# Widening the routed feed-forward's products to 128 rows and 128 columns of TensorE's array

**Profiler page.** One profiled execution on the slowest core, in us unless ns is written; L12 is line 12 of the kernel. 1 busy time (PEld: TensorE's weight loads), 2 busy tenths in 40 slices (PEclk: granted clock), 3 DMA queues, 4 the chain that ended last, 5 costly groups with the idle time before them and its releaser, 6 DMA issues.

```text
span 3369.3 us, 43119 instructions
## 1 busy us (share of the span) xinstructions
PE 2305.6 (68%) x11313; PEld 1675.8 (50%) x11314; DVE 1941.7 (58%) x5172; ACT 917.7 (27%) x2375; POOL 1611.3 (48%) x1673
## 2 busy tenths in 40 slices
PE   2775477777755777676689999825677767753394
PEld 1464255554544554454467777614555545533262
DVE  6654677777764544455434444368677777776232
ACT  0330122221234554545334434302122222101020
POOL 0004377777517777773265565000677777500303
PEclk8887678888887888888589999967788887875555
DMA  4213244444324444442212222051444444302233
GB/s 116 73 42 84 74 126 131 131 135 129 98 74 125 132 134 133 131 130 64 82 43 51 59 57 45 24 181 68 117 130 131 131 129 128 95 0 51 77 100 111
DMA packets 175390, 326.23 MB, mean 97 GB/s; under 512 B 36838, under 2 KB 116889, under 8 KB 175027
## 3 DMA queue, kind: packets, MB, share of 16 engines
q0 software_dynamic: 75360, 188.47, 21.1%
q1 hardware_dynamic: 99924, 136.46, 13.1%
HBM read 279.26 MB, written 45.54 MB: 96 GB/s over the span
## 4 chain that ended last, share of the span: by engine, by line
PE 46%; DVE 24%; issue 10%; POOL 10%; DMA 4%; ACT 3%; DVEq 2%; SPq 1%; POOLq 0%; ACTq 0%
PE PS L2030 17%; POOL arena L683 8%; PE PS L1942 6%; PE PS L1954 5%; DVE arena L1065 4%; PE PS L1845 3%; PE PS L1911 3%; DVE arena L1086 2%; PE PS L2229 2%; PE PS L2223 2%; DMA arena<-tab,idx 1%; DVE MA L733 1%; PE PS L1932 1%; DVE keys L756 1%; DVE X L1168 1%
## 5 line engine op out<-in xcount | busy, mean ns | idle before, releaser
L683 POOL DMA_INDIRECT arena<-tab,idx x1608 | 1556.2, 968 | 1362.8 <-issue 765.6
L2030 PE MATMUL PS<-arena,oneh 128*128 128x272 f32 (+1 forms) x3216 | 975.1, 459 | 173.3 <-DVE arena L1065 82.8
L2030 PEld LDWEIGHTS PS<-arena,oneh 128*128 128x128 f32 x3216 | 689.9, 234 | 404.5 <-DVE arena L1065 123.7
L1086 DVE TENSOR_TENSOR arena<-arena,PS 128x272 f32 (+1 forms) x804 | 315.4, 392 | 203.1 <-PE PS L2030 99.9
L1065 DVE TENSOR_TENSOR arena<-arena,PS 128x512 f32<-128x512 f32 (+1 forms) x584 | 296.6, 560 | 34.1 <-DVE MX L733 8.8
L1539 ACT ACTIVATE oneh<-PS 128x1024 f32<-128x1024 bf16 x204 | 208.8, 1023 | 335.7 <-PE PS L1973 335.7
L1845 PE MATMUL PS<-ident,arena 128*128 128x128 f32 (+2 forms) x447 | 95.8, 370 | 264.8 <-DVEq L730 127.0
L733 DVE TENSOR_TENSOR_SCAN MA<-flN,sS 128x128 f32<-128x128 bf16 x102 | 43.4, 425 | 342.5 <-ACT sS L1539 342.5
L1942 PE MATMUL PS<-arena 128*128 128x320 f32 x640 | 220.2, 468 | 20.0 <-ACT arena L1556 18.6
L1845 PEld LDWEIGHTS PS<-ident,arena 128*128 128x128 f32 (+2 forms) x447 | 78.2, 196 | 287.8 <-issue 160.5
L1954 PE MATMUL PS<-arena 128*128 128x256 f32 x800 | 202.9, 399 | 22.8 <-DVE arena L1162 22.8
(11 more groups left out here) (351 smaller groups left out, 3089.9 us busy)
## 6 DMA issues: line engine op xcount, KB each, us to landing
onehT<-rel_rows_m SPq DMA_DIRECT2D x84, 512.0 KB, 4.0
arena<-tab,idx POOLq DMA_INDIRECT x1608
y_units<-arena SPq DMA_DIRECT2D x20, 640.0 KB, 5.6
arena<-y_units SPq DMA_DIRECT2D x5, 2560.0 KB, 12.9
tab<-arena SPq DMA_DIRECT2D x15, 660.0 KB, 3.4
onehT<-rel_rows_f SPq DMA_DIRECT2D x18, 512.0 KB, 4.4
xs<-arena SPq DMA_DIRECT2D x1, 7168.0 KB, 38.6
arena<-xs SPq DMA_DIRECT2D x14, 512.0 KB, 4.0
```

Of the source, the lines that this page charges most:

```text
L683: pool.indirect_dma_start(out=R[:, j, u, 0:c + 8], out_offset=None, in_=tab[g], in_offset=bass.IndirectOffsetOnAxis(ap=idx[:, j, u:u + 1], ...
L1086: tt(a, a, b, ALU.add).then_inc(S("step_done"), 1)
L2030: ins = mm(to, oneh[:, u // G, u % G, :], R[:, j, u, 0:c + 16], start=(u % 2 == 0), stop=(u % 2 == 1))
```

**Timings so far.**

| what | value |
|---|---|
| median of 3 runs | 3368.53 us (3365.84 to 3369.44) |
| the profiled execution's own time, its span | 3371.08 us, 3369.3 us |
| granted TensorE clock, mean of the span | 0.794 |
| first product of the hidden features starts | 3173.0 us |
| last product of the result starts | 3318.5 us |
| load of four tiles (512 KB), issue to landing | 4.0 us |

**Computes.**

```python
B, K, D = (512, 16, 256)
E = 32
H = int(D * 0.25)          # 64 hidden features
# for each row x (256 features) and its chosen expert e:
#   y = relu(x @ W1[e] + b1[e]) @ W2[e] + b2[e]     W1[e]: 256 x 64, W2[e]: 64 x 256
```

**Change tried.** The product of the hidden features takes 128 columns of W1, the expert's 64 and the next 64 that follow in memory, and fills 128 partitions of PSUM; the ReLU still reads only the first 64. For this the slice of W1 is copied by two instructions of 128 elements in place of one of 2x64. The product of the result contracts over 128 rows: rows 65 to 127 of the hidden features and of W2 are zero. GpSimd zeroes those rows of W2, and the sync engine waits for that before it loads the bias row and the small router weights. VectorE zeroes the rows of the hidden features once.

```diff
-        W2x = arena[0:65, 6800:6800 + EXP1 * C]
+        W2x = arena[:, 6800:6800 + EXP1 * C]
+        W1w = (arena[:, 15000:17112], arena[:, 17048:19160])
...
-        w1s = R3[:, 4608:4864].rearrange("p (b k f) -> p b k f", b=2, k=2)
-        hs = R3[0:65, 4864:5120].rearrange("p (b n) -> p b n", b=2)
+        w1s = R3[:, 4608:5120].rearrange("p (b k f) -> p b k f", b=2, k=2)
+        hs = R3[:, 5120:5376].rearrange("p (b n) -> p b n", b=2)
...
+            sp.wait_ge(S("w2_zero"), 1)
             load(W2x[64:65, :], A["L1_ffn_b2"].rearrange("e c -> (e c)").unsqueeze(0), "ld_moe1")
...
+            pool.wait_ge(S("fin_done"), 4)
+            pool.memset(W2x[64:P, :], 0.0).then_inc(S("w2_zero"), 1)
...
+            L(v.memset(hs[64:P, :, :], 0.0))
             L(v.memset(hs[64:65, :, :], 1.0))
...
-                copy(w1s[:, b, :, :], W1x[:, :, bass.ds(at_, F1)]).then_inc(S("w1_ready"), 1)
+                for h in range(2):
+                    copy(w1s[:, b, h, :], W1w[h][:, bass.ds(at_, 2 * F1)]).then_inc(S("w1_ready"), 1)
...
-                pe.wait_ge(S("w1_ready"), n + 1)
+                pe.wait_ge(S("w1_ready"), (n + 1) * 2)
...
-                    ins = mm(bank(2 + b)[0:64, 0:P], w1s[:, b, h, :], xsT[:, b, h, :], start=(h == 0), stop=(h == 1))
+                    ins = mm(bank(2 + b)[:, 0:P], w1s[:, b, h, :], xsT[:, b, h, :], start=(h == 0), stop=(h == 1))
```

**After the run.** Faster: a run takes 2.3% less time than it did.

The changed kernel takes 3294.05 us, median of 4 runs, against 3368.99 us for the kernel before, median of 4: a ratio of 0.9766, 95% interval 0.9737 to 0.9795. The profiled execution took 3294.21 us with a span of 3292.5 us, 76.8 us less than the span before.

A forecast was written before the change was run, and what follows sets the result against it. The prediction took the tile loop to be bound by TensorE at the low clock: 3368.5 us less 62 saved in the loop plus 4 for the zeroing of W2, about 3311 us, between 3298 and 3345.

The forecast's parts named there:

- That the clock would rise: Tile loop: filling the array in all products lifts TensorE's clock from 1.2 to 2.4 GHz some microseconds in.
- That a tile would take 1.45 us: Tile loop: 2.62 us a tile falls to about 1.31 if all scales with the clock; 1.45 was taken.
- the forecast 1.45, 84 and 3311 us: 1.45 us a tile; 84 us for 56 tiles plus 3 us at the low clock; 3311 us for the kernel.
- An allowance of 0.14 us a tile because ScalarE comes close: Tile loop: ScalarE's ReLU and two copies make 0.96 us a tile, plus gaps, so 1.45 was taken over 1.31.
- 4 us for the zeroing of W2: Ahead of the loop: GpSimd's zeroing delays the router's weights, which the chain waits for; 4 us allowed, priced by no row.
- 62 us saved in the loop: Tile loop: 84 us, 62 us less than before, all of the saving on the path.
- That the clock might stay low with wider loads costing 21 us: Tile loop: clock stays 0.50, weight loads grow from 219 to 314 ns, up to 21 us; about 3390 us, slower 0.13.

**Why the prediction had the mechanism right and the size wrong.**

The main cause of the 75 us is TensorE's clock in the tile loop, worth 51 to 64 of the loop's 78.0 us. It stood at 0.50 (1.2 GHz) through the loop of before and stands at 1.00 (2.4 GHz) from 5.5 us after the loop's first transpose in the loop of after, because the products now fill the array. A second cause, worth the other 14 to 27 us, came with it: the gaps around the products on 64 columns are gone. The loop went from 146.7 to 68.7 us, and everything outside it moved by about 1 us.

- **That the clock would rise: right.** The prediction read a TensorE that was busy for 30.00 of 30 us at 0.50 as a sign that busy time does not earn the upper level, and the part of the array in use as the difference. With 65 rows in both products (which leaves out 63 of each 128 rows of the first one's sum), no gaps and the engine busy 10.00 of 10 us, the clock stayed at 0.50 and the kernel took 3340.04 us. With all of the array filled and a small product on 64 columns added to each tile, which makes a gap as long as those of before, it was 1.00, and 3304.59 us. With the narrow products kept and two useless full products added to each tile it was 1.00 as well, and the loop became shorter, 130.4 us in place of 146.7. It did not take the whole change: with the columns alone filled, or the rows alone, the clock rose to 1.00 too (3292.3 and 3307.55 us).
- The Trainium skill, page "TensorE: Matmul & The Clock Gate", section "What's actually happening", says that the throttled level is the default and that activity releases it. The loop of after agrees, with 0.50 at first and 1.00 later. The page speaks of how busy the engine has been; the busy time of a profile is not a measure of that, by the 10.00 of 10 us at 0.50.
- **That a tile would take 1.45 us: wrong, and this is the step that failed.** It was built from half of 2.62 us, 1.31, and an allowance for ScalarE. Measured is 1.10 us at the full clock, and 1.23 as the mean of the loop, with the first tiles and about 0.8 us lost every eight tiles at the turn of the loop. Of the 2.62 us, 0.48 were gaps at the changes between the full-width transposes and results and the 64-column products: at the same low clock the full shapes take 2.14 us a tile. Half of that is 1.07, and a tile takes nearly that. The profile of before showed them, as 18.4 us of idle time ahead of the weight loads of each of the two products, 0.33 us a tile each, put down to "issue" (together 0.66 us, more than the 0.48 us that came back). With the rows widened and the 64 columns kept, the gaps stayed: 1.42 us a tile at the full clock, 83.0 us for the loop and 3307.55 us in all. That is near the forecast 1.45, 84 and 3311 us, but by luck: the gaps there, which did not halve either, stand where the forecast had ScalarE.
- The Trainium skill, page "TensorEngine Tiling (Array Packing)", section "Key Properties", says that changing the tiling mode drains TensorE. The trace agrees for 64 columns, 0.32 us a tile at the full clock; 65 rows made no gap.
- **An allowance of 0.14 us a tile because ScalarE comes close: not needed.** The two copies took 0.50 us together as a pair and the ReLU 0.36, 0.86 us a tile, and TensorE remained the bound, busy for 9.58 of 10 us.
- **4 us for the zeroing of W2: wrong, it cost nothing that shows.** GpSimd zeroed the rows in 6.9 us (1.08 of them before 3052 us, 5.84 after), while the sync engine was still issuing the large weight loads. The router's weights, which the chain waits for, landed at 3065.55 + 10.44 = 3075.99 us, against 3064.80 + 11.15 = 3075.95 before. The 1.5 us by which the loop starts later are not shown to be its doing: with the same zeroing, the loop's first product started anywhere from 3166.8 to 3179.4 us in the runs with other shapes.
- **How the sum came out.** Forecast were 62 us saved in the loop and 4 lost ahead of it; measured are 78.0 saved and 1.5 lost. The time fell 4 us below the range; its lower end, 3298 us, is what 1.31 us a tile and no cost of the zeroing come to.
- **That the clock might stay low with wider loads costing 21 us: did not happen.** (Its terms come to 3368.5 + 21 + 4, about 3394 us and not 3390.) At the low clock the full shapes are the shorter ones, 2.14 against 2.62 us a tile; so with the clock low the kernel would still have gained, about as much as with 65 rows in both products, 3340.04 against 3371.48 us.

The gaps are worth more at the low clock than at the full one, so the split depends on the order in which one counts. At the full clock they are worth 83.0 - 68.7 = 14.3 us, which leaves 63.7 of the 78.0 us to the clock. At the low clock, they are worth 0.48 x 56 = 27 us, which leaves 51.

One part stays open. The columns alone, with 65 rows kept in the result's product, took 3292.3 us, no different from the whole change; but they fill columns and remove gaps at once, and products with idle columns and no gaps were not tried. So it is shown, in one run, for idle rows in both products that they hold the clock without a gap, and not for columns.

**What to carry to other kernels.**

Where TensorE is busy without a break and the granted clock still stands at 0.50, look at the shapes: filling the array with columns that nobody reads, or with rows of zeros, adds no streamed column and doubled the clock here. Before halving a time for a doubled clock, take out of it what does not stream, the gaps around a change of shape above all: here 0.48 us a tile at the low clock were still 0.32 us at the full one. Here the wider columns alone would have done, with no zeroed rows.

**What the runs showed of the hardware that was not expected.**

- Rows that only multiply zeros count as filled. With the rows alone widened, by zeros, the clock rose from 0.50 to 1.00.
- A product on 64 columns with only 2 moving columns, set between full ones, cost 0.60 us at the low clock (1.20 us for two) and 0.40 us at the full clock (1.50 against 1.10 us a tile). Two of them per tile kept the clock at 0.50 all through the loop, 3409.73 us, and one did not, 3304.59 us.
- A full array is not enough. In the changed kernel, the router's products ahead of the loop use 128 rows and 128 columns but stream only 32 columns each. They were busy for 19.86 of 22 us, their weight loads for 19.72, and the clock, at 1.00 just before, stood at 0.51:

```profile
3086.00:3108.00 22.00, 19.86 (x97) 19.72 (x96) 6.51 (x27) 0.00 (x0) 0.00 (x0) 0.51 0.00 1
```

- The change from 128 to 65 rows cost nothing that shows: 2.13 us a tile against 2.14 at the low clock, 1.10 against 1.10 at the full one.
